# Causal row maxima: an add-and-minimum instruction on VectorE with a mask in SBUF, in place of a mask product on TensorE and a plain maximum

## The diff under test

The mask product and its stationary copy of the identity are left out on TensorE. The mask becomes an SBUF tile of 512 columns: 384 columns of zeros and then the 128x128 triangle, so that the last (qt+1) blocks of it lie over a unit's columns. VectorE's `tensor_reduce` becomes a `tensor_tensor_reduce`, which reads the scores in PSUM and the mask in SBUF, takes the negated sum, writes it over the scores in PSUM, and keeps the minimum of each row in `nmx`. Two ScalarE copies at the start, of the identity and the mask, are left out with their semaphore.

```diff
--- before.py
+++ after.py
@@ -80,8 +80,7 @@
         rank = sb("rank", [P, E])
         rscale = sb("rscale", [P, 1])
         ident = sb("ident", [P, P])
-        identr = sb("identr", [P, P], F32R)
-        cmask = sb("cmask", [P, 3 * P], F32R)
+        cmask = sb("cmask", [P, T])
         tscale = sb("tscale", [P, 2])
         tsum = sb("tsum", [P, 2])
         mhalf = sb("mhalf", [P, NT])
@@ -143,7 +142,6 @@
         gates_out = sb("gates_out", [P, FH, 2, NT, E])
         wt = x3[:, 0:DK, :]
         ones = x3[:, DK, 0:P]
-        tri = gw[:, 0, 0:3 * P]
 
         ps = ctx.enter_context(nc.psum_tensor("psA", [P, 8, BANK], F32))
         MXB, STB, OTB, MIDB, SCB, WVB = (0, 1), (2, 3), 4, 5, 6, 7
@@ -154,7 +152,6 @@
         tern_ready = sem("tern_ready")
         const_v = sem("const_v")
         const_g = sem("const_g")
-        const_a = sem("const_a")
         const_p = sem("const_p")
         absum_ps = sem("absum_ps")
         scaled_w = sem("scaled_w")
@@ -462,12 +459,12 @@
 
             g_.memset(q4[:].bitcast(F32), 0.0).then_inc(cleared, 1)
             g_.memset(k4[:].bitcast(F32), 0.0).then_inc(cleared, 1)
-            g_.memset(tri, 0.0).then_inc(const_p, 1)
+            g_.memset(cmask[:], 0.0).then_inc(const_p, 1)
             g_.memset(mhalf[:], -0.5).then_inc(const_p, 1)
             g_.memset(eps[:], LN_EPS).then_inc(const_p, 1)
             g_.memset(zero[:], 0.0).then_inc(const_p, 1)
             pool.wait_ge(const_p, 4)
-            g_.affine_select(out=tri[:, P:2 * P], in_=tri[:, P:2 * P], compare_op=ALU.is_ge, fill=MASKED, base=0,
+            g_.affine_select(out=cmask[:, T - P:], in_=cmask[:, T - P:], compare_op=ALU.is_ge, fill=MASKED, base=0,
                              pattern=[[-1, P]], channel_multiplier=1).then_inc(const_g, 1)
             pool.wait_ge(cleared, 2)
             pool.wait_ge(const_g, 1)
@@ -540,9 +537,6 @@
         def _(act):
             a = nc.scalar
             act.wait_ge(first_loaded, 16 * len(FIRST_LOADS))
-            a.activation(identr[:], ident[:], ACT.Copy).then_inc(const_a, 1)
-            act.wait_ge(const_g, 1)
-            a.activation(cmask[:], tri, ACT.Copy).then_inc(const_a, 1)
 
             def project(b, r):
                 if r == FIRST_AT[0] + 1:
@@ -747,6 +741,8 @@
                         last.then_inc(v_ready, 1)
 
             def maxima(b, r):
+                if b == 0 and r == 0:
+                    dve.wait_ge(const_g, 1)
                 if 0 <= r < UNITS:
                     pair, n = divmod(r, MAXIMA)
                     qt, i = divmod(n, 2)
@@ -755,8 +751,9 @@
                         dve.wait_ge(nm_ps, g - 1)
                     dve.wait_ge(mx_ps, count + 1)
                     column = i * NT + qt
-                    v.tensor_reduce(out=nmx[:, g % 2, column:column + 1], in_=ps[:, MXB[count % 2], 0:(qt + 1) * P],
-                                    axis=AX.X, op=ALU.max, negate=True).then_inc(max_ready, 1)
+                    scores = ps[:, MXB[count % 2], 0:(qt + 1) * P]
+                    v.tensor_tensor_reduce(out=scores, in0=scores, in1=cmask[:, (NT - 1 - qt) * P:], scale=-1.0, scalar=-MASKED,
+                                           op0=ALU.add, op1=ALU.min, accum_out=nmx[:, g % 2, column:column + 1]).then_inc(max_ready, 1)
 
             def spread_heads(tile, t, layer):
                 dst = tile[:, t, :]
@@ -980,8 +977,6 @@
                         read[OTB] = [(v_ready, 2 * b + i + 1)]
 
             def maxima(b, r):
-                if b == 0 and r == 0:
-                    pe.wait_ge(const_a, 2)
                 if b == 0 and r == SUM_AT + 2:
                     pe.wait_ge(tern_ready, 1)
                     mm(ps[:, MIDB, 0:1], ones, tsum[:, 0:1], start=True, stop=True).then_inc(absum_ps, 1)
@@ -996,9 +991,7 @@
                         pe.wait_ge(max_ready, count - 1)
                     columns = max(qt + 1, 2) * P
                     bank, head = ps[:, MXB[count % 2], :], 2 * (g % WINDOW) + i
-                    mm(bank[:, 0:columns], q4[:, head, qt * P:(qt + 1) * P], k4[:, head, 0:columns], start=True, stop=False)
-                    mm(bank[:, columns - 2 * P:columns], identr[:], cmask[:, 0:2 * P] if qt else cmask[:, P:3 * P],
-                       start=False, stop=True).then_inc(mx_ps, 1)
+                    mm(bank[:, 0:columns], q4[:, head, qt * P:(qt + 1) * P], k4[:, head, 0:columns], start=True, stop=True).then_inc(mx_ps, 1)
                 n = r - TURN_AT
                 if 0 <= n < UNITS and n % MAXIMA == 0:
                     g = b * PAIRS + n // MAXIMA
```

## What the kernel has to compute

```python
H = 16; B, T, C = x.shape; Dh = 16              # x: (8, 512, 256)
q = split_heads(x @ Wq + bq)                     # (B, H, T, Dh)
k = split_heads(x @ Wk + bk)
v = split_heads(x @ Wv + bv)
att = jnp.einsum('bhtd,bhsd->bhts', q, k) * (1.0 / math.sqrt(Dh))
causal = jnp.tril(jnp.ones((T, T), dtype=bool))
att = jnp.where(causal[None, None], att, -jnp.inf)
att = jax.nn.softmax(att, axis=-1)
o = jnp.einsum('bhts,bhsd->bhtd', att, v)
...
```

## Baseline

| | before |
|---|---|
| time, median of 3 runs | 3197.8 us (3194.8 to 3197.83) |
| the profiled execution's own time | 3200.71 us |
| its span in the profile | 3199.0 us |
| TensorE (PE) busy | 2987.9 us, 93% |
| weight loads (PEld) busy | 2332.3 us, 73% |
| VectorE (DVE) busy | 2473.2 us, 77% |
| ScalarE (ACT) busy | 1575.8 us, 49% |
| GpSimd (POOL) busy | 1497.4 us, 47% |
| first and last mask product (L1000) | 29.3 and 806.9 us |

### One profiled run, no edit

The page is one execution under the profiler, slowest core; times in us unless marked ns, Lnnn a source line. Parts: engine busy times, 40 slices in busy tenths (PEclk is TensorE's granted clock), DMA queues, the critical chain, the costliest instruction groups (busy, mean ns, idle before and its releaser), DMA issues.

```text
span 3199.0 us, 58024 instructions
## 1 busy us (share of the span) xinstructions
PE 2987.9 (93%) x15506; PEld 2332.3 (73%) x15506; DVE 2473.2 (77%) x6560; ACT 1575.8 (49%) x3806; POOL 1497.4 (47%) x2132
## 2 busy tenths in 40 slices
PE   7899999999866499999999999999999999999997
PEld 4566666666433388888888888888888888888886
DVE  4566677767553588888888888888888888888887
ACT  2457766766653244444444444444444444444444
POOL 1223344344433254555555555545455555555555
PEclk8999999999886699999999999999999999999999
DMA  4222222221000400101010111010010001011111
GB/s 123 81 74 64 90 65 65 85 87 37 25 24 27 188 27 30 65 27 39 26 69 26 39 56 39 26 69 26 37 58 28 38 26 70 26 39 57 47 39 59
DMA packets 61591, 169.85 MB, mean 53 GB/s; under 512 B 12432, under 2 KB 26128, under 8 KB 50704
## 3 DMA queue, kind: packets, MB, share of 16 engines
q1 hardware_dynamic: 61456, 168.28, 15.2%
HBM read 132.06 MB, written 35.65 MB: 52 GB/s over the span
## 4 chain that ended last, share of the span: by engine, by line
PE 63%; DVE 1%; issue 1%; POOL 1%; DMA 0%; ACT 0%; DVEq 0%; SPq 0%; POOLq 0%; ACTq 0%
PE psB L1699 54%; PE psB L1778 6%; PE psB L1767 3%; DMA stage<-in_wf 0%; DVE vacc L1564 0%; POOL total L1425 0%; DVE pTB L1613 0%; DVE vhl L1603 0%; POOL total L1430 0%; ACT acc L1530 0%; DVE part L1564 0%; DVE nmaxB L1607 0%; POOL rstdC L1413 0%; POOL acc L1436 0%; DVE vacc L1560 0%
## 5 line engine op out<-in xcount | busy, mean ns | idle before, releaser
L1699 PE MATMUL psB<-whl,cT 128*128 128x512 f32 x3120 | 777.0, 397 | 4.1 <-DVE vacc L1564 2.4
L1699 PE MATMUL psB<-whl,xhlB 128*128 128x512 f32 x3072 | 745.3, 391 | 0.3 <-DVE part L1560 0.2
L1699 PEld LDWEIGHTS psB<-whl,cT 128*128 128x128 f32 x3120 | 579.1, 188 | 143.4 <-DVE vacc L1564 7.6
L1699 PEld LDWEIGHTS psB<-whl,xhlB 128*128 128x128 f32 x3072 | 577.2, 188 | 128.0 <-DVE part L1560 1.2
L1479 ACT ACTIVATE weighted<-psB,go 128x256 f32<-128x256 f32 x1040 | 430.2, 470 | 374.7 <-PE psB L1699 359.9
L1425 POOL TENSOR_TENSOR total<-weighted 128x256 f32<-128x256 f32 x260 | 191.9, 738 | 845.4 <-ACT weighted L1479 811.0
L1564 DVE SCALAR_TENSOR_TENSOR vacc<-psB,gs,vacc 128x128 f32<-128x128 f32 x1536 | 435.5, 343 | 44.3 <-PE psB L1699 40.6
L1425 POOL TENSOR_TENSOR total<-total,weighted 128x256 f32<-128x256 f32 x520 | 399.3, 768 | 71.0 <-ACT weighted L1479 37.9
L758 DVE TENSOR_REDUCE nmx<-psA 128x1 f32<-128x128 f32 (+3 forms) x512 | 245.4, 486 | 228.6 <-PE psA L1000 226.5
L1489 ACT ACTIVATE vhl<-vsum 128x128 fp32r<-128x128 f32 x256 | 79.5, 311 | 456.7 <-DVE vsum L1599 456.7
L1564 DVE SCALAR_TENSOR_TENSOR part<-psB,go,part 128x256 f32<-128x256 f32 x520 | 225.6, 475 | 40.2 <-PE psB L1699 40.2
(11 more groups left out here) (191 smaller groups left out, 5028.6 us busy)
## 6 DMA issues: line engine op xcount, KB each, us to landing
xhlB<-routed_input SPq DMA_DIRECT2D x65, 1024.0 KB, 4.8
stage<-in_wf SPq DMA_DIRECT2D x8, 2304.0 KB, 9.5
split_heads<-raw SPq DMA_DIRECT2D x30, 512.0 KB, 2.9
q<-split_heads SPq DMA_DIRECT2D x192, 64.0 KB, 2.2
k<-split_heads SPq DMA_DIRECT2D x192, 64.0 KB, 2.3
routed_input<-xhl SPq DMA_DIRECT2D x8, 1024.0 KB, 4.0
x_in<-in_x SPq DMA_DIRECT2D x8, 512.0 KB, 4.3
x<-in_x SPq DMA_DIRECT2D x8, 512.0 KB, 5.0
```

The lines of the kernel that those rows point to most:

```text
L1699: last = mm(out, stationary(s), moving(m), start=(k == 0), stop=(k == n - 1))
```

## Timing with the edit

Faster: a run takes 0.78% less time than it did.

The changed kernel takes 3172.5 us (median; 3171.7 to 3173.4), and the kernel before, timed beside it, 3196.9 us. The ratio is 0.9922 with a 95% interval of [0.9907, 0.9938]: 24 us saved, where 36 had been forecast.

What follows compares the result with a forecast made beforehand. TensorE was taken to set the pace where the change acts, with VectorE staying below it. The sum was -56 us of mask products + 20 us of new waits = -36 us, giving 3162 us, within 3138 to 3200 us.

Steps and rivals of the forecast that it cites:

- TensorE sets the pace where the change acts: Between 100 and 800 us TensorE is busy for 646 of 700 us at clock 0.99, VectorE for 484 us.
- The two ScalarE copies at the start: Leaving out two copies on ScalarE at the kernel's start was held to be worth next to nothing.
- The product costs 0.11 us of TensorE each, 56 us in all, nearly all of it on the path: On TensorE, one 256-column matmul and weight load fewer per unit, 512 x 0.11 = 56 us saved.
- 20 of the 56 us come back as new waits: TensorE waits anew for the maxima, ScalarE's and GpSimd's results, as a fuller VectorE is late more often: 20 us.
- The new VectorE instruction costs 56 ns more, and perhaps a second instruction of 156 ns: On VectorE, 29 us more over 512 units; a second instruction reading out the extreme may add 80 us.
- The way to the slower side: New VectorE instruction at half rate, some 0.45 us more per unit; VectorE's 684 us bounds the stretch: 3225 us; slower 0.12.
- the first term: The saving on TensorE from 512 mask products left out, at 0.11 us each: 56 us.
- The term for what comes back: New TensorE waits for the maxima, ScalarE's and GpSimd's results, taking back 20 us of the 56.

## Looking back

### Why the prediction had the direction right and the gain half too large

The kernel became 24 us faster (3196.9 to 3172.5, ratio 0.9922 [0.9907, 0.9938]). **The main cause is the mask product that TensorE no longer runs**: with the product left out and the plain maximum kept on VectorE, and so no mask at all, the kernel took 3169.1 us (ratio 0.9915 [0.9899, 0.9932]), as good as all of it. With the new VectorE instruction alone, and the product kept, it took 3200.5 us, 3 us more than before. The forecast was 3162 us, 36 us of gain: 56 us off TensorE, less 20 us of new waits. The time fell within the stated range.

- *TensorE sets the pace where the change acts.* Right in the main. With 512 products fewer the stretch of the row maxima shortened by 25.9 us (777.5 to 751.6), and the rest of the span by only 3 us. The two ScalarE copies at the start, priced at next to nothing, were worth at most 1.2 of these: the first unit starts at 27.9 us instead of 29.1.
- *The product costs 0.11 us of TensorE each, 56 us in all, nearly all of it on the path.* This is where the sum went wrong. The distance between two starts was read rightly, but only 24 to 28 us of the 56 came out as time, and TensorE's busy time in the stretch fell by 41 us (716.0 to 674.6), not by 56. Two things fit the other 15 us, both by estimate. The prediction put nothing for the clock, and TensorE was busy at its lower level of 1.2 GHz for 33.8 us before and 55.3 us after. A matmul of 256 columns there has 0.21 us to the next start instead of 0.12 (medians behind the mask product in the kernel before), so 21 us more at that level cost some 10 us. And a matmul that no other follows closely counts with its whole 0.28 us: TensorE's unbroken stretches of work rose from 119 to 161, some 7 us more at 0.17 us each. Issuing the product twice shows the same from the other side. It cost 37 us and not 56, while TensorE's idle time fell from 61.5 to 48.2 us and its busy time at the lower clock from 33.8 to 20.2 us.
- *20 of the 56 us come back as new waits.* The size was near: TensorE's idle time in the stretch rose by 15.5 us (61.5 to 77.0). What ended it was VectorE for 18.3 us before and 30.1 after, ScalarE for 30.9 and 33.2, transfers for 11.0 and 10.2, and GpSimd for none. The reason given, a VectorE made fuller by its new instruction, was not needed for it: with the plain instruction kept and the product left out, idle time rose by 18.2 us. TensorE reaches its wait earlier, and VectorE's own queue of other work does not move. Relieving VectorE did not take the idle time away either. With its maxima cut to 128 columns, the rest of each row left out, the changed kernel gained 13 us, but TensorE was idle for 78.2 us instead of 77.0: waits ended by VectorE fell from 30.1 to 22.0 us, and waits ended by transfers and ScalarE rose by 9. The gain went with 17 us less of busy time at the lower clock. The same cut in the kernel before gained 5 us.
- *The new VectorE instruction costs 56 ns more, and perhaps a second instruction of 156 ns.* Too high as work. The main one takes 13 to 14 ns more (697 against 683 ns at 512 columns); the second exists and takes 140 ns, but the next VectorE instruction can start at the same moment as it does, so an instruction holds VectorE for 0.22 us at 128 columns against 0.21 before (medians). Only the result comes 66 ns later, and the whole instruction is worth about 3 us of the kernel's time, 6 at most by the interval. That an operation with an accumulator output is two instructions, the main one and a read of the accumulator, is also what the Trainium skill says (*VectorE: DVE Perf Modes*, section "Two Vector instructions with no wait between them"); the trace agrees, with 512 of each.
- *The way to the slower side: VectorE becomes what bounds the stretch, at half the rate.* It did not happen: the instruction that reads PSUM and SBUF and writes PSUM ran within 2 to 3% of the plain maximum's time at 256 and 512 columns. The 3225 us for this case also don't follow from their own sum: 684 us of VectorE work in a stretch of 700 us make the kernel slower only if VectorE also waits in it, and no wait was priced.

The step that missed is thus the first term: 56 us of the product's own distance were taken as 56 us off TensorE's busy time, and nothing was put down for the clock or for matmuls that no longer follow each other closely. The term for what comes back was near in size (20 against 15.5 us of idle time), partly by luck, as its reason was a price for the new instruction that was too high.

How far the clock is a cause stays open. The shares granted over all four runs of each agree with the traces: 0.963 to 0.965 for the changed kernel, 0.966 to 0.967 with the product left out and the plain maximum kept, 0.967 to 0.968 with the maxima cut to 128 columns, and mostly 0.967 to 0.970 for the kernel before. So the 3 us between the changed kernel and the one with the plain maximum, and the 13 us that the cut gave, can in part be the clock's (some 8 us each in the profiled runs, by estimate). But no run held the clock up while it let the waits be, and idle time and clock changed together.

### What to carry to other kernels

Price work that is taken off the busiest engine by the distance between starts, and then expect less than that price when the engine works in order with four others and two buffers between them: here 24 to 28 of 56 us. Three things fit the rest by their size, and each wants a term of its own: waits that the engine now meets early, work at a lower granted clock, and matmuls that stand alone. No run isolated the last two. Issuing the suspected instruction twice shows the price of the next one (37 us here), not what taking one away will give. A shorter wait for one engine is no gain by itself: look at the busiest engine's whole idle time. Where a profile adds the waits of weight loads and of matmuls, the same stall can be counted twice. And on VectorE, tell apart how long an instruction holds the engine from how late its result stands; here the two moved by 0.01 and 0.07 us.

### What the runs showed of the hardware

An add and a minimum over a tensor in PSUM and one in SBUF, with the result written back to PSUM and the extreme kept, took 296, 435, 563 and 699 ns at 128, 256, 384 and 512 columns; the plain maximum, which reads one tensor and writes one column, took 287, 421, 552 and 684 ns. A second operand from SBUF and a full-width write to PSUM cost 9 to 15 ns together. The read of the accumulator (140 ns) does not keep the next instruction waiting: in 302 of 512 cases that one started within 5 ns of the read, and in most of the others it waited for TensorE. The 280 ns that the trace gives for a matmul of 256 columns are no measure of its price: starts were 0.11 to 0.12 us apart at full granted clock and 0.21 us at the lower level, and taking out 512 of them took 46.6 us off TensorE's busy time and 24 us off the kernel. The Trainium skill says the same of such busy time (*Perfetto Trace Analysis*, section "Identifying the Most-Contended Engine": it is "not a good measure of how close you are to roofline"); here the busy share was 93% before and after.
